# Graph network on one core: index preparation and P/Q tables in one block, weight loads moved

**Trace summary.** One profiled execution on the slowest core, in us unless ns is written; L12 is line 12 of the kernel. 1 busy time (PEld: TensorE's weight loads), 2 busy tenths in 40 slices (PEclk: granted clock), 3 DMA queues, 4 the chain that ended last, 5 costly groups with the idle time before them and its releaser, 6 DMA issues. The chain is left out here.

```text
span 4477.7 us, 95261 instructions
## 1 busy us (share of the span) xinstructions
PE 3267.1 (73%) x18297; PEld 2687.8 (60%) x18297; DVE 2709.7 (61%) x10919; ACT 1475.0 (33%) x4311; POOL 3229.8 (72%) x3389
## 2 busy tenths in 40 slices
PE   3688888888757777777766777777676777777776
PEld 2465656655536666666655666666565666666665
DVE  5677777777766666666654444444444555555555
ACT  1576766676532222222221111111211222222221
POOL 1677777777657777777767777777776777777775
PEclk8788888788778877788777777777877777777777
DMA  4433333333232222222222222222222222222222
GB/s 108 108 97 97 97 97 97 97 97 96 60 66 70 69 69 69 69 70 70 69 60 64 65 66 66 65 65 66 65 66 57 72 71 72 72 72 71 73 72 61
DMA packets 365991, 337.11 MB, mean 75 GB/s; under 512 B 165840, under 2 KB 297844, under 8 KB 365940
## 3 DMA queue, kind: packets, MB, share of 16 engines
q0 software_dynamic: 106496, 218.32, 18.9%
q1 hardware_dynamic: 257768, 115.04, 9.8%
q10 hardware_dynamic: 1676, 3.20, 0.3%
HBM read 303.71 MB, written 32.45 MB: 75 GB/s over the span
## 5 line engine op out<-in xcount | busy, mean ns | idle before, releaser
L658 POOL DMA_INDIRECT rows<-h_tab,idx_stage x2496 | 2369.3, 949 | 813.5 <-issue 667.2
L1139 PE MATMUL bank<-arena,rows 128*128 128x128 f32 x4992 | 1101.9, 334 | 864.8 <-DMA rows<-h_tab,idx_stage 809.8
L1139 PEld LDWEIGHTS bank<-arena,rows 128*128 128x128 f32 x4992 | 795.6, 217 | 1125.9 <-DMA rows<-h_tab,idx_stage 996.4
L658 POOL DMA_INDIRECT rows<-q_tab,idx_stage x832 | 803.7, 966 | 339.5 <-issue 228.0
L1161 PE MATMUL bank<-arena,w_all 128*128 128x128 f32 x4992 | 1025.1, 391 | 2.5 <-ACT arena L1201 2.5
L1161 PEld LDWEIGHTS bank<-arena,w_all 128*128 128x128 f32 x4992 | 982.0, 301 | 6.1 <-ACT arena L1201 3.1
L668 ACT CAST idx_stage<-src_c 128x4 int32 (+1 forms) x848 | 161.0, 191 | 2401.4 <-PE bank L1139 2304.1
L1296 DVE TENSOR_TENSOR acc<-acc,bank 128x16 f32 x2496 | 429.9, 172 | 646.4 <-PE bank L1161 373.6
L1277 DVE TENSOR_SCALAR arena<-iota_row,arena 128x128 f32<-128x128 f32 x1664 | 484.3, 370 | 15.2
L1201 ACT COPY arena<-bank 128x512 f32<-128x512 f32 x624 | 361.4, 579 | 0.1
L758 PE MATMUL bank<-ident,rows 128*128 128x128 f32 x832 | 211.9, 324 | 157.5 <-DMA rows<-q_tab,idx_stage 153.3
(11 more groups left out here) (206 smaller groups left out, 3948.2 us busy)
## 6 DMA issues: line engine op xcount, KB each, us to landing
rows<-h_tab,idx_stage POOLq DMA_INDIRECT x2496
arena<-reset_tab SPq DMA_DIRECT2D x104, 256.0 KB
arena<-h_tab SPq DMA_DIRECT2D x416, 64.0 KB, 1.8
h_tab<-arena SPq DMA_DIRECT2D x209, 64.0 KB, 2.0
p_ring<-p_tab SPq DMA_DIRECT2D x832, 12.0 KB
rows<-q_tab,idx_stage POOLq DMA_INDIRECT x832
arena<-fac_tab SPq DMA_DIRECT2D x832, 0.8 KB
arena<-rel_tab SPq DMA_DIRECT2D x208, 48.0 KB
```

What stands on the lines that cost most here:

```text
L658: pool.indirect_dma_start(rows[:, t, :], None, table, bass.IndirectOffsetOnAxis(ap=idx_stage[:, t:t + 1], axis=0)).then_inc(row_landed[t], 16)
L1139: last = nc.tensor.matmul(banks[c][:, t * P:(t + 1) * P], rows[:, slot * GROUP + t, :], onehot[:, c, t, :], start=(t == 0), stop=True, ski ...
```

**Old kernel.**

| | before |
|---|---|
| median of 3 executions | 4470.26 us |
| lowest, highest | 4469.52, 4471.57 us |
| profiled execution | 4479.44 us |
| its span | 4477.7 us |
| TensorE clock granted, mean | 0.781 of full |
| busy: PE, DVE, ACT, POOL | 73%, 61%, 33%, 72% |
| first block | 0 to 57.7 us |
| `window_tables` | 57.7 to 74.5 us |
| P/Q block | 74.5 to 130.4 us |

**Reference program.**

```python
# N = 6250 nodes of 128 features, E = 106250 edges sorted by dst, 8 edge types
# edge convolution:
h   = mish(concat([x[dst], x[src] - x[dst]]) @ W1 + b1)   # = mish(P[dst] + Q[src])
m   = h @ W2 + b2
agg = segment_max(m, dst)
x   = layernorm(x + batchnorm(agg))
# three relational convolutions, each:
xw  = einsum('nd,rdo->rno', h, W);  seg = etype * n + dst
msg = xw[etype, src] / max(counts[seg], 1)
h   = res + relu(segment_sum(msg, dst) + h @ root + bias) # res = x @ res_w + res_b
out = layernorm(x + h)
```

**Change tried.** The first block, the first call of `window_tables` and the P/Q block become one block, in which the table work is put between the chunks. The three loads of x in halves become five in pieces that ScalarE's queue issues at the start. The two casts of src and types, two of P's rounding copies and the table copies go from VectorE to ScalarE; P's last subtraction goes to GpSimd, with the fills of `acc` and `cnt` cut into chunks. The per-chunk copy of x (`x_now`) and the two copies of each base row through TensorE are gone; the base row comes from DRAM. The convolution weights are loaded in the norm block, into whose buffer (`w_all`) P and Q chunks are put until then. `key_rn` is worked out at the start of the first convolution sweep. In the edge sweep, the activation table is loaded behind the first index copies instead of ahead of them.

```diff
 # SyncE, merged block
-                sp.wait_ge(filled, 1)
-                for table, edges in ((dst_i, dst), (src_i, src), (type_i, edge_type)):
+                for i, (table, edges) in enumerate(((dst_i, dst), (src_i, src), (type_i, edge_type))):
...
+                    if i == 0:
+                        sp.dma_start(w_pq[:, P:2 * P], w1[D:2 * D, :]).then_inc(w1_landed, 16)
+                        sp.dma_start(w1a[:, :], w1[0:D, :]).then_inc(w1_landed, 16)
...
+                    sp.wait_ge(table_turned, 1)
+                    sp.dma_start(lo_row, span_tab[0:COLS].rearrange("(a n) -> a n", a=1)).then_inc(lo_row_landed, 16)
+                    sp.wait_ge(rel_bf_ready, 1)
+                    sp.dma_start(rel_tab.rearrange("(a q) e -> q a e", q=P), rel_bf).then_inc(stored[0], 16)
+                    sp.wait_ge(reset_ready, 1)
                     sp.dma_start(reset_tab.rearrange("(a q) e -> q a e", q=P), reset_bf).then_inc(stored[0], 16)
+                for c in range(CHUNKS):
+                    k, n = c % 2, width(c) // P
+                    sp.wait_ge(q_taken, c + 1)
+                    sp.dma_start(q_tab[c * CHUNK:c * CHUNK + n * P, :]..., q_rows[:, k, 0:n, :]).then_inc(q_stored[k], 16)
...
+                    sp.wait_ge(p2_made, c + 1)
+                    sp.dma_start(p_tab[c * CHUNK * SPLIT:(c * CHUNK + n * P) * SPLIT, :]..., p_parts[:, k, 0:n, :, :]).then_inc(p_stored[k], 16)
 # GpSimd
+                def third_part(c):
+                    k, n = c % 2, width(c) // P
+                    pool.wait_ge(p1_made, c + 1)
+                    pool.tensor_tensor(p_parts[:, k, 0:n, 2, :], left[:, k, 0:n, :], p_parts[:, k, 0:n, 1, :],
+                                       ALU.subtract).then_inc(p2_made, 1)
+                    pool.memset(acc[:, c * CHUNK:c * CHUNK + n * P], -BIG)
+                    pool.memset(cnt[:, c * CHUNK:c * CHUNK + n * P], 0.0)
+                for c in range(2):
+                    third_part(c)
                 pool.wait_ge(span_ready, 2)
...
+                for c in range(2, CHUNKS):
+                    third_part(c)
 # VectorE
+                def first_part(c):
+                    dve.wait_ge(pq_done, c + 1)
...
+                    if c >= 2:
+                        dve.wait_ge(p2_made, c - 1)
+                    nc.vector.tensor_tensor(left[:, k, 0:n, :], banks[4 + k]..., b1_rows..., ALU.add).then_inc(left_ready, 1)
+                def second_part(c):
+                    dve.wait_ge(p0_made, c + 1)
+                    nc.vector.tensor_tensor(left[:, k, 0:n, :], left[:, k, 0:n, :], p_parts[:, k, 0:n, 0, :],
+                                            ALU.subtract).then_inc(rest_ready, 1)
...
 # ScalarE
-                act.wait_ge(landed, 16 * 9)
-                for a, b in ((0, whole // 2), (whole // 2, whole)):
+                for i, (a, b) in enumerate(PIECES):
                     act.dma_start(x_all[:, a:b, :], x[a * P:b * P, :].rearrange("(t p) d -> p t d", p=P)
...
+                act.wait_ge(ints_landed[1], 48)
+                nc.scalar.copy(src_f, src_i).then_inc(cast_ready, 1)
+                act.wait_ge(ints_landed[2], 48)
+                nc.scalar.copy(type_f, type_i).then_inc(cast_ready, 1)
+                for s in range(CHUNKS + 2):
+                    # xt of chunk s; Q and P part 0 of chunk s - 1; P part 1 of chunk s - 2;
+                    # reset_bf at s = 0, table copies at s = 2, 3, 4
...
 # TensorE
+                for s in range(CHUNKS + 1):
+                    # transposes of chunk s (wait x_landed[piece_of(s)]), products of chunk s - 1;
+                    # table transposes at s = 1, 2, 3, 4, facts at s = 6 (wait order_known) and 8
...
 # edge sweep, ScalarE
-                    nc.scalar.preload_act_table_set("natural_log_exp_and_others")
                     for k in range(SLOTS):
                         stage_indices(act, k, k)
+                    nc.scalar.preload_act_table_set("natural_log_exp_and_others")
 # norm block, SyncE
+                for k in range(LAYERS):
+                    sp.dma_start(w_all[:, k * R * P:(k + 1) * R * P]..., conv_w[k].rearrange("r d n -> d r n")).then_inc(landed, 16)
+                    sp.dma_start(root_all[:, k * P:(k + 1) * P], conv_root[k]).then_inc(landed, 16)
+                sp.dma_start(resw_sb[:, :], res_w).then_inc(landed, 16)
 # first convolution sweep, VectorE, ahead of its steps
+                    if first:
+                        link = linker(dve, turned)
+                        link(nc.vector.tensor_scalar(key_in, keys[:, :, 1], 0.0, None, ALU.is_ge))
...
+                        link(nc.vector.tensor_scalar(key_rn, key_at, -1.0, None, ALU.add))
```

More of the change, by code:

```diff
@@ L256, in build_gnn @@
         dst_i, src_i, type_i = (take([BLOCKS, P], I32) for _ in range(3))
-        src_f, type_f, starts, lasts, tmp_r = (take([BLOCKS, P]) for _ in range(5))
-        reset_bf = take([BLOCKS, P], BF16)
-        hi, wide, lo_c, lo_next, lo_pair, step_up, leap = (take([BLOCKS]) for _ in range(7))
-        breach, pair, top = take([1]), take([3]), take([1, 8])
-        hits = take([MAX_STEPS])
+        starts, lasts, tmp_r, rel = (take([BLOCKS, P]) for _ in range(4))
+        src_f, type_f = (t.bitcast(F32) for t in (src_i, type_i))
+        reset_bf, rel_bf = (take([BLOCKS, P], BF16) for _ in range(2))
+        rel_c, lastw = (take([COLS]) for _ in range(2))
+        lo_row = src_i[0:1, :, :].rearrange("p a e -> p (a e)").bitcast(F32)
+        work = starts.rearrange("p a e -> p (a e)")
+        hi, wide, lo_c, lo_next, lo_pair, step_up, leap = (take([BLOCKS]) for _ in range(7))
+        breach, pair, top, picks = take([1]), take([3]), take([1, 8]), take([4])
+        hits = take([MAX_STEPS], F32, 1)
+        pace = take([COLS // GROUP], F32, 1)
+        xt = take([2, CHUNK])
+        left = take([2, GROUP, P])
+        scratch = w_all[:, 0:SPLIT * CHUNK + 2 * CHUNK]
+        p_parts = scratch[:, 0:SPLIT * CHUNK].bitcast(BF16).rearrange("p (k t c d) -> p k t c d", k=2, t=GROUP, c=SPLIT)
+        q_rows = scratch[:, SPLIT * CHUNK:].rearrange("p (k t d) -> p k t d", k=2, t=GROUP)
         FULL = E // P
@@ L264, in build_gnn, with piece_of @@
         TAIL = E - FULL * P
+        TILES_X = N // P
+        PIECES = [(0, GROUP), (GROUP, 4 * GROUP), (4 * GROUP, 8 * GROUP), (8 * GROUP, TILES_X)]
+        def piece_of(c):
+            return next(i for i, (a, b) in enumerate(PIECES) if c * GROUP < b) if c * GROUP < TILES_X else len(PIECES)
         with nc.Block() as block:
@@ L276, in _ @@
[L276 to L289, removed]
+                                 edges[FULL * P:E].rearrange("(a e) -> a e", a=1)).then_inc(ints_landed[i], 16)
@@ L290, in _ @@
+                    if i == 0:
+                        sp.dma_start(w_pq[:, P:2 * P], w1[D:2 * D, :]).then_inc(w1_landed, 16)
+                        sp.dma_start(w1a[:, :], w1[0:D, :]).then_inc(w1_landed, 16)
+                        sp.dma_start(b1_rows[:, :], b1.rearrange("(a n) -> a n", a=1).to_broadcast([P, P])).then_inc(b1_landed, 16)
+                with nc.allow_non_contiguous_dma("one value per tile, rows of 256 bytes"):
+                    sp.wait_ge(consts_ready, 1)
                     sp.dma_start(span_tab[COLS:COLS + 2 * GROUP].rearrange("(a n) -> a n", a=1), past_end[:, :]).then_inc(span_stored, 16)
@@ L358, in _ @@
[L358 to L364, removed]
@@ L365, in _ @@
-                nc.vector.tensor_scalar(lo_c, lo[:, :], float(N), None, ALU.min).then_inc(span_ready, 1)
+                def first_part(c):
+                    k, n = c % 2, width(c) // P
+                    dve.wait_ge(pq_done, c + 1)
+                    if c == 0:
+                        dve.wait_ge(b1_landed, 16)
+                    if c >= 2:
+                        dve.wait_ge(p2_made, c - 1)
+                    nc.vector.tensor_tensor(left[:, k, 0:n, :], banks[4 + k][:, 0:n * P].rearrange("p (t d) -> p t d", d=P),
+                                            b1_rows[:, None, :].to_broadcast([P, n, P]), ALU.add).then_inc(left_ready, 1)
@@ new lines, in _ @@
+                dve.drain().then_inc(pads_ready, 1)
+                dve.wait_ge(consts_ready, 1)
+                link(nc.vector.tensor_scalar(iota_split[:, :], iota_p[:, :], -(SPLIT - 1) / 2, 1.0 / SPLIT, ALU.add, ALU.mult))
+                link(nc.vector.tensor_scalar(iota_split[:, :], iota_split[:, :], ROUND, None, ALU.add))
+                link(nc.vector.tensor_scalar(iota_split[:, :], iota_split[:, :], -ROUND, None, ALU.add))
+                nc.vector.tensor_reduce(eighth[:, :], ident[:, :].rearrange("p (k e) -> p e k", e=2 * GROUP)[:, 0:1, :], AX.X, ALU.add)
@@ new lines, in _ @@
+                dve.wait_ge(ints_landed[0], 48)
+                link(nc.vector.tensor_copy(dst_f[:, :, :], dst_i))
+                dve.wait_ge(w1_landed, 32)
+                nc.vector.tensor_tensor(w_pq[:, 0:P], w1a[:, :], w_pq[:, P:2 * P], ALU.subtract).then_inc(w1_ready, 1)
```

(182 more changed lines are left out.)

225 lines of the change are left out of this document (73 added, 152 removed).

**Estimate beforehand.** Bound by order, not work: three serial blocks precede the edge sweep. First product at 18 us, then 50, 5 and 6 put the gather near 79, 54 earlier; 4470 - 54 + 1 = 4417 us, range 4404 to 4434.

**Outcome.** Change in run time: -0.4%.

| | before | after |
|---|---|---|
| median | 4469.59 us (6 runs) | 4451.47 us (6 runs) |
| lowest, highest | 4466.71, 4471.57 | 4447.82, 4456.81 |
| ratio, 95% interval | | 0.996, 0.9949 to 0.9971 |
| profiled execution, its span | 4479.44, 4477.7 | 4456.81, 4455.1 |
| first gather of the edge sweep starts | 132.9 us | 113.0 us |

The change makes the kernel 18 us faster, a third of the 53 us forecast, and outside the range. In the profiles the first gather starts 19.9 us earlier, where 54 were forecast. The gain is there when the sweep begins, and what is missing was lost before it. The profiled executions are single ones: that of the kernel before took 9.9 us more than its median and that of the change 5.3 more.

A forecast was written before the change was run, and what follows sets the result against it.

The forecast's parts named there:

- blocks in series bound this part: Ahead of the edge sweep: three blocks end one after the other before the first gather at 132.9 us; the change overlaps them.
- an earlier first gather reaches the end: Edge sweep: the gather engine works through the whole sweep, so whatever its start gains, 54 us, the end gains.
- ScalarE, VectorE and TensorE each have about 42 us of work: Merged block: TensorE 43 us, VectorE 17 plus about 25, so 42, ScalarE 31 plus about 9.
- engines with 42 us of work which hand each other every chunk take about 50: Merged block's P/Q chunks: three engines near 42 us, handing each other every chunk, should take about 50 us.
- 5 for the last split and stores: Merged block, after the 50 us of chunks: 5 us for the last split and stores.
- the first product starts at 18 us: Start of the merged block: first product waits for edge lists, x and ScalarE's casts, until about 18 us.
- The block's end, 6 us: Between the last stores and the first gather: 6 us for the block's end and the first indices.
- the five key operations would cost about 1 us: Ahead of the first convolution sweep: five VectorE operations, about 6 us, mostly under its first gathers, cost 1 us.
- the weight loads would cost nothing: Norm block: the weights (1.8 MB) load during its first passes, ahead of its stores, at no cost.
- The feared way to end slower: P/Q chunks: GpSimd's subtraction and VectorE slow each other fourfold, 13 chunks take 135 us, kernel 4500 us; slower given 0.02.

**Why the forecast of 4417 us was wrong.**

The measured outcome is 18.1 us, 4469.59 to 4451.47, because the merged block lets the first gather of the edge sweep start 19.9 us earlier (132.9 to 113.0 us in the profiles); the forecast was 54 us earlier. Of the 34 us that are missing, 8.7 were lost ahead of the first P/Q product, 24.5 between it and the last P store, and 0.8 behind. The main cause is waits that the merged schedule creates, the largest of them at a ring of only two buffers for P chunks: a third buffer alone took 14 to 18 us off the way from the first product to the first gather.

That way is a steadier measure than the start itself, as it leaves out when the inputs landed. From one profile of each kernel, in us:

| | first product | first gather | between | gain in median time |
|---|---|---|---|---|
| forecast | 18 | 79 | 61 | 53 |
| the change | 26.7 | 113.0 | 86.3 | 18.1 |
| the change, measured again | 23.0 | 105.4 | 82.4 | 19.4 |
| with a third P buffer | 26.2 | 94.4 | 68.2 | 30.4 |
| with table copies one step earlier | 26.3 | 105.5 | 79.2 | 20.2 |
| with the cast of types behind the first chunk | 18.3 | 100.4 | 82.1 | 20.6 |
| third buffer and earlier table copies | 26.9 | 87.4 | 60.5 | 36.7 |
| all three | 18.3 | 79.5 | 61.2 | 45.3 |

**That blocks in series bound this part, and that an earlier first gather reaches the end: right.** In the profiles the first gather came 19.9 us earlier, the last one 23.9 us (4452.4 to 4428.5) and the end 22.6. With a third P buffer, table copies one step earlier and the cast of the types behind the first chunk (all three edits, below), the first gather came at 79.5 us and the kernel was 45.3 us faster than the one before.

**That ScalarE, VectorE and TensorE each have about 42 us of work: about right.** From 0 to 113 us they were busy 37.0, 39.8 and 46.9 us. TensorE's surplus came with the low clock: its granted clock was 0.81 over the chunks, and a chunk's 16 products took 3.62 us at a granted clock of 0.50 against 1.95 us at 1.00, which are the levels of 1.2 and 2.4 GHz. With all three edits the clock over the chunks was 0.96 and TensorE was 8 us less busy, so the low clock went with the waits.

**That engines with 42 us of work which hand each other every chunk take about 50: wrong, and this is the step that failed.** From the first product (26.7 us) to the last P store (106.2 us) the block took 79.5 us, where 55 were forecast (50 for the chunks and 5 for the last split and stores). The sum asked how busy each engine is and not how long a buffer is held. A P buffer is held through four engines in turn: ScalarE writes part 0 of a chunk, VectorE subtracts it, ScalarE writes part 1, which in its order stands behind part 0 of the next chunk, GpSimd subtracts that and writes the last part, SyncE stores, and 2.74 us later the store has landed. Only then may part 0 of the next chunk but one be written. A late chunk's part 0 was written at 87.64 us and the next one into the same buffer at 97.84: 10.2 us over two buffers, 5.1 us a chunk. These are 1.22 us from one part 0 to GpSimd's subtraction for the chunk before, 1.17 to the store and 2.74 until it has landed. Before, with two buffers too, VectorE made the first two parts and the remainders in one go and ScalarE only the last part; the wait for P stores came to 1.6 us in all and a chunk took about 3.6 us. With a third buffer alone, ScalarE's wait for P stores fell from 24.6 us to none that the trace shows, a late chunk from 5.1 to 3.5 us, and the ratio to the kernel before went from 0.9960 (0.9949 to 0.9971) to 0.9936 (0.9919 to 0.9952), 30.4 us where the change gained 18 to 19. The two intervals just meet; the waits in the traces carry this finding, and the ratio of all three edits, 0.9897 (0.988 to 0.9913), is clear of the change's. The Trainium skill, page "DMA: Bandwidth & Descriptors", section "Anatomy of one DMA", puts about 2.0 us of fixed cost on a transfer, most of it the receipt of the write, and adds bytes over 436 GB/s, for transfers that GpSimd issues; for the 384 KB of a P chunk that makes an estimate of 2.9 us. The trace agrees for this store, issued by SyncE, with 2.74.

**A second wait in the same step: the table transposes.** Between the products of chunks 1 and 4, about 8.5 us a chunk, the transposes of each further table wait 2.9 to 4.5 us for ScalarE's copy of the table before, which stands behind a full chunk of its other copies. With the third buffer, where these products ran at full clock, it was still 6 to 7.6 us a chunk, and with the copies moved one step earlier beside it 3 to 4.7; the way from the first product to the first gather fell by 7.7 us more. The gain rose from 30.4 to 36.7 us, with ratios that do not exclude each other, 0.9936 (0.9919 to 0.9952) and 0.9914 (0.9897 to 0.9931). Alone, with two buffers, they gained 20.2 us, not told from the change's 18 to 19: the wait for P stores grew from 24.6 to 32.9 us and took up what was won.

**That the first product starts at 18 us: wrong by 8.7 us.** ScalarE cast the edge types ahead of the chunk loop, and its wait for them ended only at 25.2 us (21.5 us when the change was measured again). With that cast behind the first chunk, the first product came at 18.3 us. Beside the other two edits this took the gain from 36.7 to 45.3 us, measured on two chips and with intervals that overlap; alone it brought 20.6 us, again not told from the change's own.

**The block's end, 6 us: right.** From the last P store to the first gather were 6.8 us.

**That the five key operations would cost about 1 us: too low by some 2 us.** While VectorE computed the keys, the first gather of the first convolution sweep started 2.7 us behind its index copy instead of 1.0 and took 1.75 us instead of 1.04, and the second took 1.38 instead of 0.94. From the index copy to the third gather that is 6.45 us instead of 3.62, 2.8 us more; in every other profile of the merged kernel it is 6.4. No run took the keys out again, so what of it reaches the end is not shown.

**That the weight loads would cost nothing: as far as the trace shows, right.** The norm block, from GpSimd's first operation to the first index copy behind it, took 70.1 us with the weight loads and 70.6 before.

**The feared way to end slower, GpSimd's subtraction slowed with its fills, did not come:** the subtraction took 1.09 us, below the 1.6 that was worked out, with fills of 0.5 each, and GpSimd waited 67.7 us for ScalarE.

With all three edits the first gather started at 79.5 us, the 79 of the forecast: the work was sized rightly and the schedule was not. The gains in median time look smaller than those of the first gather, by some 8 us: 38.5 and 30.4 with the third buffer, 45.5 and 36.7 with the earlier table copies beside it, 53.4 and 45.3 with all three. Most of that lies in which executions were profiled, as the profiled one of the kernel before took 4479.44 us, 9.9 above its median. Against that execution the three profiled ones gained 40.7, 45.5 and 47.0 us. Only with all three edits is something missing behind the start, 6.4 us, where the other profiles of the merged kernel lie up to 4 us either way; where it went stays open.

**What to carry to other kernels.**

When blocks are merged, sum the busy time of each engine, but then follow one buffer round: from its first write through every engine in order to the landing of its store. The length of that round over the number of buffers is a floor on the period (here 10.2 us over two), and a split of work over more engines can lengthen it, as here. And ask of each wait that stands first in an in-order engine whether what follows it needs it.

**What the runs showed of the hardware that was not expected.**

- The cast of 128x896 int32 to float took VectorE 5.71 us in the kernel before (L354, with GpSimd's fill of `acc` beside it) and 0.63 us for the next one of the same shape; on ScalarE the same cast takes 0.94 us.
- While VectorE worked on the keys, the first GpSimd gather started 2.7 us behind its index copy instead of 1.0, and the first two took 1.75 and 1.38 us instead of 1.04 and 0.94. The Trainium skill, page "SBUF — State Buffer", section "Who interferes with whom", says that GpSimd can't write its descriptors while some VectorE operations hold the port that both share; the trace fits that, but no run took the two apart.
- The table load of the edge sweep, moved behind the first index copies, gained nothing: another load of 1.28 us stood ahead of the copies after the change (110.56 us), beside the one behind them (112.35 us), and the first gather started 2.5 us behind SyncE's first load, as before.
- ScalarE's wait for the edge types ended at 25.2 us in one execution of the same kernel and at 21.5 us in another, and the edge sweep started at 113.0 and 105.4 us. In both the DMA engines had moved their last bytes by 22 us; in the first they moved none from 22.0 to 25.2 us. What held the wait is not shown.
